# Audio tower on eight cores: the five engines' step lists, the ring's bank numbers and some steps' engines rewritten

**Trace summary.** One profiled execution on the slowest core, in us unless ns is written; L12 is line 12 of the kernel. 1 busy time (PEld: TensorE's weight loads), 2 busy tenths in 40 slices (PEclk: granted clock), 3 DMA queues, 4 the chain that ended last, 5 costly groups with the idle time before them and its releaser, 6 DMA issues.

```text
span 144.3 us, 2981 instructions; the slowest of 8 cores (142.8 to 144.3 us)
## 1 busy us (share of the span) xinstructions
PE 134.9 (93%) x862; PEld 113.2 (78%) x862; DVE 129.5 (90%) x342; ACT 107.5 (75%) x197; POOL 104.1 (72%) x180
## 2 busy tenths in 40 slices
PE   7989996499999999998999999999999999999990
...
DVE  5194699999999999999999999999999999999971
ACT  3000816686867695799989999999899999998910
POOL 7009999273699919784847869768899996999350
PEclk9999999789999999999999999999999999999997
...
## 3 DMA queue, kind: packets, MB, share of 16 engines
...
## 4 chain that ended last, share of the span: by engine, by line
PE 50%; DVE 19%; POOL 10%; issue 7%; ACT 5%; DMA 5%; SPq 2%; DVEq 0%; POOLq 0%; ACTq 0%
PE up_ps L1297 10%; PE gate_ps L1297 10%; PE ring L1318 10%; DMA xT<-in_x_turned 5%; PE ring L1196 4%; PE ring L1164 3%; PE ring L1268 3%; PE ring L1288 3%; POOL rstd L481 3%; POOL zx L454 3%; DVE w_int L811 2%; DVE stats L844 2%; PE ring L1250 2%; POOL hT_lo L515 2%; DVE rows L900 2%
## 5 line engine op out<-in xcount | busy, mean ns | idle before, releaser
L1164 PE MATMUL ring<-conv_sb,xT 128*125 128x256 f32 x128 | 30.8, 394 | 0.6 <-DMA xT<-in_x_turned 0.6
L1164 PEld LDWEIGHTS ring<-conv_sb,xT 128*125 128x125 f32 x128 | 25.0, 197 | 5.2 <-DMA xT<-in_x_turned 1.3
L1066 DVE SCALAR_TENSOR_TENSOR u<-up_ps,step_up,u 125x1024 f32<-125x1024 f32 x16 | 20.3, 1271 | 0.6 <-ACT u L717 0.4
L1072 DVE TENSOR_REDUCE u_max<-u 125x1 f32<-125x1024 f32 x16 | 19.2, 1208 | 0.0
L481 POOL TENSOR_TENSOR rstd<-mv,neg_half 125x2 f32<-125x2 f32 x22 | 16.9, 773 | 2.9 <-DVE mv L851 2.8
L717 ACT ACTIVATE u<-gate_ps,step_gate 125x1024 f32<-125x1024 f32 x16 | 18.1, 1129 | 0.5 <-PE gate_ps L1297 0.3
L1297 PE MATMUL up_ps<-w_tern,qT 128*125 128x512 bf16 x64 | 16.5, 380 | 0.3 <-DVE qT L1052 0.3
L1297 PE MATMUL gate_ps<-w_tern,qT 128*125 128x512 bf16 x64 | 16.5, 380 | 0.0
L1318 PE MATMUL ring<-w_tern,uT 128*125 128x256 bf16 x128 | 16.0, 273 | 0.0
L558 POOL TENSOR_SCALAR u<-u,u_scale 125x1024 f32<-125x1024 f32 x14 | 15.7, 1122 | 0.1
L1318 PEld LDWEIGHTS ring<-w_tern,uT 128*125 128x125 bf16 x128 | 14.2, 137 | 1.1
...
## 6 DMA issues: line engine op xcount, KB each, us to landing
...
```

The costliest lines, as they stand in the source:

```text
L1066: dve.scalar_tensor_tensor(out=u[0:T, i % U_BUFS, :], in0=up_ps[0:T, :], scalar=step_up[0:T, i:i + 1], in1=u[0:T, i % U_BUFS, :], op0=ALU. ...
L1072: dve.tensor_reduce(u_max[0:T, i:i + 1], u[0:T, i % U_BUFS, :], AX_X, ALU.max, apply_absolute_value=True).then_inc(signal("u_max", i), 1)
L1164: last = pe.matmul(dst, xT[:, PAIR * p + n, j, :], conv_sb[:, j, :], start=(p == 0 and n == 0 and j == 0), stop=(p > 0 and n == PAIR - 1 a ...
```

**Old kernel.**

- median of 3 runs: 146.93 us (146.89 to 162.44)
- profiled execution: own time / span: 146.19 us / 144.3 us
- spans of the cores: 142.8 to 144.3 us
- PE busy: 134.9 us (93%)
- VectorE (DVE) busy: 129.5 us (90%)
- ScalarE (ACT) / GpSimd (POOL) busy: 107.5 us (75%) / 104.1 us (72%)
- chain that ended last, by engine: PE 50%, DVE 19%, POOL 10%, issue 7%, ACT 5%, DMA 5%

**Computes.**

```python
fused = einsum('btkc,ock->bto', xp, conv_w) + conv_b          # xp: rows in pairs
h = _layernorm(gelu(_layernorm(fused, ln1_g, ln1_b) + mean(xp, axis=2)), ln2_g, ln2_b)
# attention on a = layernorm(h)
scores = einsum('bsd,de,bte->bst', a, qk, a) / 16; masked by tril
h = h + einsum('bst,btd,de->bse', softmax(scores), a, ov)
# feed-forward on f = layernorm(h); 256 -> 1024 -> 256
_bitlinear = lambda x, w: einsum('bsi,oi->bso', _act_quant(x), _weight_quant(w))
out = h + _bitlinear(silu(_bitlinear(f, w_gate)) * _bitlinear(f, w_up), w_down)
```

**Change tried.** All five lists are rewritten and the ring's bank numbers with them; what a step does, the set of steps and the loads stay. Steps change engines too. On VectorE `norm_3` goes from 2 to 7 sequences, `norm_a` from 0 to 4, `q_round` from 0 to 6, `add_ffn` from 4 to 6; `shift_a` goes from 7 pairs to 3, `copy_v` from 2 to 0, `sum_x` from 5 pairs to 4, and pair 0's `sum_x` now stands on GpSimd, pair 1's on VectorE. The core of the diff, with lines left out:

```diff
 TENSOR_ORDER = """
-    conv:0/0 turn_x:0/1 conv:1/2 turn_x:1/3 conv:2/0 conv:3/1 turn_x:2/2 turn_x:3/3 conv:4/0 weight_total:0/2
-    conv:5/1 turn_h:1/2 conv:6/3 turn_h:0/2 make_aT:1/0 turn_x:5/1 make_v:1/2 turn_x:4/0 make_aT:0/1 make_v:0/2
-    make_scores:1/1 make_scores:0/3 turn_h:2/2 conv:7/0 turn_p:0/2 turn_p:1/3 turn_x:6/1 make_pv:0/2 make_aT:2/3
...
-    make_gate:0 make_pv:3/0 make_aT:4/2 turn_p:5/1 turn_q:1/3 make_gate:1 make_pv:5/0 make_up:1 make_gate:2
...
-    make_gate:15 turn_u:10/2 make_up:15 turn_u:11/1 down:9/0 turn_u:12/3 down:10/2 turn_u:13/1 down:11/3 down:12/2
-    turn_u:15/1 turn_u:14/3 down:13/0 down:15/2 down:14/1
+    conv:0/3 turn_x:0/2 conv:1/0 turn_x:1/3 conv:2/2 turn_x:2/1 conv:3/0 conv:4/3 turn_h:0/1 turn_x:3/2 conv:5/0
+    turn_x:4/2 weight_total:0/3 conv:6/1 turn_x:5/3 turn_h:1/0 make_aT:0/2 make_v:0/0 make_aT:1/3
+    make_scores:0/2 make_scores:1/0 conv:7/3 turn_h:2/1 turn_p:0/0 make_v:1/2 turn_x:6/0 make_pv:0/1 make_aT:2/2
...
+    turn_h:4/1 turn_q:1/2 make_gate:0 make_pv:3/0 turn_p:5/3 make_up:0 make_aT:4/1 make_gate:1 make_pv:5/0
...
+    make_gate:14 down:8/3 make_up:14 down:10/2 make_gate:15 turn_u:11/0 make_up:15 turn_u:13/1 turn_u:12/2
+    down:9/3 down:11/0 down:13/1 turn_u:14/2 down:12/3 turn_u:15/1 down:14/0 down:15/1
 """
 VECTOR_ORDER = """
-    bias_parts:0 bias_left:0 bias_middle:0 bias_rest:0
-    double_ln1:0 sum_x:0 stats_1:0 stats_1:1 moments_1:0 scale_1:1 scale_1:0 add_skip:0
-    add_skip:1 stats_1:3 stats_1:2 stats_2:0 moments_1:1 stats_2:1 moments_2:0 scale_1:2 scale_2:1 scale_2:0
-    scale_1:3 add_skip:2 add_skip:3 stats_1:4 stats_1:5 stats_2:3 stats_2:2 moments_1:2 h_finish:0 moments_2:1
-    scale_2:2 scale_1:4 stats_a:1 stats_a:0 scale_1:5 moments_a:0 stats_1:7 add_skip:4 stats_1:6 add_skip:5
-    scale_2:3 h_finish:1 moments_1:3 stats_a:2 stats_a:3 scale_1:7 scale_1:6 moments_a:1 sum_x:4 stats_1:8
...
-    inv_sum:4 u_top:1 u_top:2 add_att:8 u_scale:1 stats_3:8 times_up:3 add_att:9 stats_3:9 hT_hi:7 u_max:3
-    moments_3:4 neg_max:6 times_up:4 u_top:3 q_max:5 u_scale:3 u_scale:2 q_inv:5 u_max:4 norm_3:8
...
-    down_step:10 u_max:15 u_top:15 u_scale:14 u_scale:15 down_step:14 u_round:15 u_round:14 add_ffn:9
-    down_step:12 copy_uT:15 down_step:15 copy_uT:14 add_ffn:13 add_ffn:15 add_ffn:14
+    bias_parts:0 bias_left:0 bias_middle:0 bias_rest:0 double_ln1:0 sum_x:1 stats_1:1 stats_1:0 moments_1:0
+    scale_1:0 scale_1:1 add_skip:1 add_skip:0 stats_2:1 stats_2:0 stats_1:2 moments_2:0 stats_1:3 scale_2:1
+    moments_1:1 scale_2:0 scale_1:3 scale_1:2 add_skip:2 sum_x:3 add_skip:3 h_finish:0 stats_2:2 stats_2:3
+    stats_a:1 stats_1:5 stats_a:0 stats_1:4 moments_a:0 moments_1:2 moments_2:1 scale_1:5 scale_1:4 shift_a:0
+    stats_1:6 stats_1:7 add_skip:4 add_skip:5 moments_1:3 scale_2:3 scale_1:6 scale_1:7 scale_2:2 stats_1:8
+    center_2:2 stats_1:9 h_finish:1 moments_1:4 scale_1:8 stats_a:3 scale_1:9 add_skip:7 add_skip:6 stats_a:2
...
+    inv_sum:5 q_max:2 stats_3:6 q_inv:2 u_max:0 moments_3:3 u_top:0 neg_max:4 q_round:4 add_att:10 times_up:1
+    add_att:11 norm_a:13 norm_a:14 norm_3:7 u_scale:0 inv_sum:4 q_int:2 u_max:1 times_up:2 norm_3:6 hT_hi:6
+    q_max:3 stats_3:10 u_max:2 q_inv:3 u_top:2 q_scale:3 u_top:1 times_up:3 q_round:7 stats_3:11 u_scale:2
...
+    u_max:14 u_top:14 times_up:15 down_step:9 u_scale:14 u_max:15 down_step:12 u_top:15 add_ffn:11 u_scale:15
+    down_step:15 u_round:15 copy_uT:15 add_ffn:14 add_ffn:15
 """
 SCALAR_ORDER = """
-    attn_hi:0 gelu:0 attn_hi:1 gelu:1 weight_abs:0 weight_abs:1 gelu_sum:4 gelu_sum:5 weight_abs:2 square_2:4
-    square_2:5 norm_a:3 gelu_sum:7 norm_2:5 norm_a:2 norm_2:4 gelu_sum:6 square_2:7 square_2:6 copy_hT:1 hT_hi:1
...
+    gelu:0 attn_hi:0 gelu:1 attn_hi:1 weight_abs:0 weight_abs:1 norm_a:1 gelu_sum:5 norm_a:0 gelu_sum:4
+    weight_abs:2 square_2:5 square_2:4 copy_hT:0 hT_hi:0 gelu_sum:6 gelu_sum:7 norm_2:5 norm_2:4 square_2:6
...
 """
 GPSIMD_ORDER = """
-    sum_x:1 rstd_1:0 sum_x:2 attn_lo:0 rstd_1:1 rstd_2:0 sum_x:3     rstd_1:2 attn_lo:1 rstd_2:1 center_2:2 rstd_a:0 rstd_1:3     rstd_a:1 var_eps_2:2 rstd_2:2 shift_2:2 h_scale:2 var_eps_2:3 hT_lo:1 rstd_2:3 rstd_1:5 shift_2:3
-    hT_lo:0 rstd_1:4 rstd_a:2 h_scale:3 h_shift:3 rstd_2:5 rstd_1:6 shift_2:5 hT_lo:2     rstd_a:3 h_scale:5 h_shift:5 add_att:3 rstd_2:4 add_att:2 rstd_3:0     rstd_a:5 rstd_3:1 rstd_1:7 h_scale:4 h_shift:4 q_round:0 q_round:1     rstd_a:4 rstd_2:6 rstd_3:2 shift_3:2 rstd_2:7 q_scale:1 q_round:2 shift_2:7 q_round:3     rstd_a:6 h_scale:7 q_steps:1 q_scale:2 h_shift:7 rstd_3:3 shift_3:3 q_round:5 hT_lo:6 q_steps:2
-    q_round:4 q_scale:3 rstd_a:7 rstd_3:5 shift_a:7 q_round:7 q_round:6 u_round:0
...
+    sum_x:0 rstd_1:0 sum_x:2 rstd_2:0 rstd_1:1 attn_lo:0 attn_lo:1 rstd_a:0 rstd_1:2 rstd_2:1 sum_x:4 rstd_1:3
+    var_eps_2:2 rstd_1:4 rstd_2:2 shift_2:2 hT_lo:0 rstd_a:1 h_scale:2 rstd_1:5 var_eps_2:3 rstd_2:3 sum_x:7
+    rstd_a:2 h_scale:3 h_shift:3 shift_a:2 rstd_1:6 rstd_2:5 shift_2:5 rstd_a:3 shift_a:3 hT_lo:2 rstd_2:4
...
+    hT_lo:6 hT_lo:7 down_step:0 q_round:6 add_att:8 down_step:2 add_att:9 q_steps:3 rstd_3:5 shift_3:5 rstd_3:4
...
+    add_ffn:13 add_ffn:12
 """
...
```

More of the change, by code:

```diff
@@ L47 @@
 TENSOR_ORDER = """
-    conv:0/0 turn_x:0/1 conv:1/2 turn_x:1/3 conv:2/0 conv:3/1 turn_x:2/2 turn_x:3/3 conv:4/0 weight_total:0/2
-    conv:5/1 turn_h:1/2 conv:6/3 turn_h:0/2 make_aT:1/0 turn_x:5/1 make_v:1/2 turn_x:4/0 make_aT:0/1 make_v:0/2
-    make_scores:1/1 make_scores:0/3 turn_h:2/2 conv:7/0 turn_p:0/2 turn_p:1/3 turn_x:6/1 make_pv:0/2 make_aT:2/3
-    make_pv:1/1 make_scores:2/3 turn_h:3/2 make_v:2/0 turn_x:7/1 turn_p:2/2 make_v:3/3 make_aT:3/0 make_pv:2/2
-    turn_h:5/3 make_scores:3/0 make_aT:5/1 make_v:5/3 turn_p:3/2 turn_q:0/0 make_scores:5/1 make_up:0 turn_h:4/3
@@ L58 @@
-    make_gate:10 turn_u:6/3 down:3/2 make_up:10 make_gate:11 down:2/0 down:4/1 turn_q:6/3 make_up:11 make_gate:12
-    down:6/3 make_up:12 down:5/0 make_gate:13 turn_q:7/2 make_up:13 down:7/3 make_gate:14 make_up:14 down:8/0
-    make_gate:15 turn_u:10/2 make_up:15 turn_u:11/1 down:9/0 turn_u:12/3 down:10/2 turn_u:13/1 down:11/3 down:12/2
-    turn_u:15/1 turn_u:14/3 down:13/0 down:15/2 down:14/1
+    conv:0/3 turn_x:0/2 conv:1/0 turn_x:1/3 conv:2/2 turn_x:2/1 conv:3/0 conv:4/3 turn_h:0/1 turn_x:3/2 conv:5/0
@@ new lines @@
+    turn_x:4/2 weight_total:0/3 conv:6/1 turn_x:5/3 turn_h:1/0 make_aT:0/2 make_v:0/0 make_aT:1/3
+    make_scores:0/2 make_scores:1/0 conv:7/3 turn_h:2/1 turn_p:0/0 make_v:1/2 turn_x:6/0 make_pv:0/1 make_aT:2/2
+    turn_x:7/0 turn_p:1/3 turn_h:3/1 make_scores:2/2 make_pv:1/3 make_aT:3/1 turn_p:2/0 make_v:2/2 turn_h:5/3
+    make_scores:3/0 make_v:3/2 make_aT:5/1 make_pv:2/2 turn_p:3/3 make_v:5/1 turn_q:0/0 make_scores:5/3
+    turn_h:4/1 turn_q:1/2 make_gate:0 make_pv:3/0 turn_p:5/3 make_up:0 make_aT:4/1 make_gate:1 make_pv:5/0
@@ new lines @@
+    make_scores:4/2 make_up:1 make_gate:2 make_v:4/1 turn_p:4/3 make_up:2 turn_h:6/0 make_gate:3 make_pv:4/3
+    turn_h:7/1 make_up:3 make_gate:4 make_aT:6/2 make_aT:7/0 make_up:4 make_gate:5 make_scores:6/1
+    make_scores:7/0 make_up:5 make_v:7/3 make_v:6/2 turn_p:7/1 make_gate:6 turn_u:1/3 turn_p:6/1 make_pv:7/0
+    make_up:6 make_pv:6/1 make_gate:7 turn_u:3/0 make_up:7 down:0/2 make_gate:8 down:1/1 make_up:8 make_gate:9
+    down:2/0 make_up:9 turn_u:4/2 down:3/1 make_gate:10 turn_u:6/3 make_up:10 turn_q:6/1 make_gate:11 down:4/3
@@ L62 @@
+    make_up:11 down:6/2 make_gate:12 down:5/1 make_up:12 make_gate:13 down:7/1 turn_q:7/3 make_up:13 turn_u:10/0
+    make_gate:14 down:8/3 make_up:14 down:10/2 make_gate:15 turn_u:11/0 make_up:15 turn_u:13/1 turn_u:12/2
+    down:9/3 down:11/0 down:13/1 turn_u:14/2 down:12/3 turn_u:15/1 down:14/0 down:15/1
 """
 VECTOR_ORDER = """
-    bias_parts:0 bias_left:0 bias_middle:0 bias_rest:0
-    double_ln1:0 sum_x:0 stats_1:0 stats_1:1 moments_1:0 scale_1:1 scale_1:0 add_skip:0
-    add_skip:1 stats_1:3 stats_1:2 stats_2:0 moments_1:1 stats_2:1 moments_2:0 scale_1:2 scale_2:1 scale_2:0
@@ L67 @@
-    scale_1:3 add_skip:2 add_skip:3 stats_1:4 stats_1:5 stats_2:3 stats_2:2 moments_1:2 h_finish:0 moments_2:1
-    scale_2:2 scale_1:4 stats_a:1 stats_a:0 scale_1:5 moments_a:0 stats_1:7 add_skip:4 stats_1:6 add_skip:5
-    scale_2:3 h_finish:1 moments_1:3 stats_a:2 stats_a:3 scale_1:7 scale_1:6 moments_a:1 sum_x:4 stats_1:8
-    add_skip:6 stats_1:9 shift_a:1 weight_mean:0 add_skip:7 moments_1:4 weight_steps:0 weight_round:1
-    weight_round:0 center_2:3 scale_1:8 stats_1:11 stats_1:10 sum_x:5 shift_a:0 h_shift:2 stats_a:5
@@ L72 @@
[L72 to L81, removed]
@@ L82 @@
-    inv_sum:5 stats_a:13 add_att:7 moments_a:6 add_att:6 stats_3:6 stats_3:7 times_up:0 moments_3:3 q_inv:2
-    shift_a:6 u_max:0 add_att:10 times_up:1 add_att:11 stats_a:14 stats_a:15 neg_max:4 moments_a:7 hT_hi:6
-    stats_3:11 q_max:3 q_inv:3 stats_3:10 u_top:0 moments_3:5 times_up:2 u_scale:0 u_max:2 u_max:1
```

(73 more changed lines are left out.)

3 lines of the change are left out of this document (2 added, 1 removed).

**Predicted.** TensorE, without a gap from 74 us, was taken as the late bound, VectorE nearly full, with slack earlier. About 2 us won at the front and VectorE's net near zero gave 146.9 - 2.1 = 144.8 us, range 142.0 to 148.3.

**After the run.** New time over old: 1.059, so slower.

The changed kernel is slower: its time is 1.059 times that of the kernel before, 95% interval 1.048 to 1.070. Its runs took 155.01, 155.95, 156.68, 167.05 and 167.16 us beside 146.89 to 147.87 us of the kernel before; the two long ones, in which two cores ran at a clock of 0.81 to 0.82, and one of 162.44 us of the kernel before are not in the ratio. The profiled execution took 155.01 us, its span is 153.2 us (before: 144.3 us), and its cores lie between 150.2 and 153.2 us.

The account below looks back on a forecast made before the run.

Parts of the forecast that it names:

- VectorE, nearly full, can only become a new limit: In 110 to 130 us VectorE is busy 19.65 of 20 us, TensorE 19.98; reordering gains next to nothing there.
- A conv step waits 3.2 us for its bank, and the change gives it another; about 2 us are won: Between 20 and 28 us, conv:4 gets a bank last read by add_skip; about 2 of a possible 5 us credited.
- Pair 0's sum on GpSimd can start earlier, as its data land earlier: At the front, pair 0's skip sum replaces pair 1's, 1.84 + 1.15 us ahead of the first rstd; the front should tighten.
- The added VectorE steps are roughly paid for by the shift steps that leave, at 0.80 us each: net near zero: On VectorE, some 17 added steps against leaving shift_a steps at 0.80 us each, copies and a skip sum; net near zero.
- the 0.68 us that was taken as their ceiling: The rstd chain's time on another engine, nearest price for VectorE's some 17 added steps; such a step should be shorter.
- The strongest way to the other side: about 150 us if the front stays open and VectorE's load grows by 3 us: GpSimd delays pair 1's rstd_1, TensorE's early hole stays, already full VectorE gains 3 us: about 150 us; no separate chance.
- one step of GpSimd would hold up the next: On GpSimd, rstd_2 of pair 0 holds up rstd_1 of pair 1, so TensorE's hole stays; part of the 150 us case.
- Slower by over 2%: Whole kernel: chance 0.14, beside 0.50 for within 2% and 0.36 for faster by over 2%.

**Why the kernel became slower, and where the prediction went wrong.**

The time rose by 5.9%. Two moves of steps between engines, put into the old kernel without any of the new order, made it 5.3% slower (interval 4.6 to 6.0%): the first two skip sums exchanged between GpSimd and VectorE (alone 1.85%), and eleven norms and six roundings moved to VectorE (alone 3.6%). These two moves are the main cause as far as the runs show it: they suffice to make the old kernel as slow, and the changed kernel's own trace has what they bring, 5.4 us more work and 2.6 us more idle time of VectorE ahead of its last `times_up` (silu(gate) times up, sequence 15; mean of the eight cores), 5.4 and 2.3 us in the old kernel with both.

The remaining 0.6% is less than the intervals can tell from nothing, but it is no price of the new order. The new order with both moves taken out again was 5.6% slower than the kernel before (5.1 to 6.0%), by waits: VectorE was idle for 15.1 us instead of 4.7. So the two moves alone cost over 5%, the rest of the change alone costs over 5%, and together they cost 5.9%, not the sum. And the equal work of VectorE, 125.2 us in the changed kernel and in the old one with both moves, is in part an offset. In the changed kernel six weight roundings, the same steps in every kernel, take 9.9 us instead of 7.6; the three that are longer began while GpSimd was in a step on a pair's rows. Against that stand steps that leave VectorE only there, two norms of 1.6 us in all among them.

Point by point, 144.8 us being predicted, in a range of 142.0 to 148.3:

- *VectorE, nearly full, can only become a new limit.* This held, more sharply than it was put: VectorE had no room left before. From 28 to 138 us it was busy for 107.6 of 110 us in the old kernel and 107.5 in the new one. It needed 119.8 us of work to reach the last `times_up` before, and 125.2 us after. With the norms and roundings alone added to the old kernel it had 5.8 us more to do, and that step came 5.7 us later. TensorE was just as full in the old kernel, 109.1 of the same 110 us, so the trace does not show that VectorE alone set the pace there.

- *A conv step waits 3.2 us for its bank, and the change gives it another; about 2 us are won.* This step failed. The wait itself did vanish, but nothing was won: with the exchange undone and all else new, TensorE waited 3.0 us, up to 30 us, for a norm on ScalarE instead, its granted clock was 0.79 from 28 to 36 us, and VectorE's idle time was 5.8 us instead of 4.7. A gap of TensorE was read as time to be had, while VectorE, which had to feed what follows, had no gap there: it was busy for 7.87 of 8 us in that very stretch.

- *Pair 0's sum on GpSimd can start earlier, as its data land earlier.* This step failed. The sum also needs constants that VectorE doubles after its four bias steps, and the profile puts the last 8.0 us of GpSimd's idle time down to them, not to the data; so GpSimd idled until 11.5 us, and it then took 3.3 us for what VectorE had done in 0.9. The first `turn_x` started at 14.3 us instead of 11.6 (mean of the cores). The granted clock was 0.75 of 2.4 GHz between 10 and 20 us on the slowest core, where it had been 1.00: in that core's slices it stands at about half, 1.2 GHz, around 9.6 and around 17 us, the first time after TensorE had waited 2.1 us for its first data, the second after 1.9 us of waiting for the sum. The next conv step took 4.48 us instead of 3.46. The Trainium skill, in "TensorE: Matmul & The Clock Gate", section "What's actually happening", has only these two levels and lets idleness throttle the engine; the trace agrees. With the exchange alone in the old kernel, VectorE's idle time grew by 3.3 us and the span by 3.0: here an idle stretch ahead of a queue that hardly pauses again was paid in full.

- *The added VectorE steps are roughly paid for by the shift steps that leave, at 0.80 us each: net near zero.* This is the term that was mis-sized most. The net was +5.4 us of busy time. The two sides were never added up: four shift steps at 0.80 us are 3.2 us, and 17 steps at anything near the 0.68 us that was taken as their ceiling are up to 11.6 us. The four that left had taken 2.4 us in all (0.70 to 0.81 us for three of them, 0.15 us for the fourth), and one that stayed grew to 1.18 us. The eleven norms and six roundings that came took 8.7 us in the new kernel, each counted by itself (mean of the cores), where 0.40 us for a norm and 0.35 for a rounding would make 6.5; two other norms of 1.6 us in all left. A further 2.3 us is the stretch of the weight roundings, which no term of the prediction had.

- Most of the difference between 8.7 and 6.5 us is two norms of 1.38 and 1.42 us where the others take 0.40. In the trace of after they run beside two steps of GpSimd on the rows of a pair:

```profile
66.77 1.28 POOL L503 TENSOR_TENSOR rows<-rows,vec 125x512 f32<-125x512 f32 x1
66.82 2.72 DVE L875 TENSOR_SCALAR hn<-rows,mva,rstda 125x256 f32<-125x256 f32 x2
68.12 1.27 POOL L508 TENSOR_TENSOR rows<-rows,vec 125x512 f32<-125x512 f32 x1
```

The norms end at 68.20 and 69.54 us, 0.15 us after the GpSimd step beside each. "SBUF — State Buffer" of the Trainium skill, section "Who interferes with whom", gives a mechanism: a `tensor_scalar` of VectorE in a two-port mode and a GpSimd instruction share one pair of ports, and the later one stands still until the first is done. The trace agrees in that each norm lasts until just after the GpSimd step; in which mode it ran, the trace does not show. That these norms would be short without the overlap is argued from the others; none of the kernels run took the overlap away while leaving the step on VectorE.

- *The strongest way to the other side: about 150 us if the front stays open and VectorE's load grows by 3 us.* The sign and the load as an ingredient were right and the size too small: 5.4 us of load. The front became longer rather than staying as it was, and, as far as the runs show, not for the reason given, that one step of GpSimd would hold up the next: the skip sum waited for its constants, and with the exchange undone the first `turn_x` started at 11.5 us again. Slower by over 2% was given a chance of 0.14.

Two attempts at repair show what the new order is worth. Taking the eleven norms and six roundings off VectorE again inside the new lists gave no gain, 7.4% over the kernel before (6.9 to 7.9%): VectorE's busy time fell by 6.0 us and its waits grew by 9.8 us, since its list expected results at once that ScalarE had behind other work. And moving urgent steps forward at three places of the queues of ScalarE and GpSimd, after the exchange was undone, cost another 1.6%. So the new lists hang together, and their load cannot be taken back by hand step by step. Whether a list laid out afresh around the lighter load would beat the kernel before was not tried. The 1.8 us for which TensorE waits near the end, with a transposing DMA queued behind three stores, is worth about 1 us by the mean span, and the times do not settle it: putting the DMA ahead of the stores again gave a ratio of 1.052 against 1.059, with overlapping intervals.
